# A two-layer transformer kernel: matmuls among the last transposes and logits, one-hot rows split anew between three engines, an earlier register load, and a wait in the tail

## The diff under test

Four edits, in the order of the program's time:

- **Turns and logits.** `transpose_xn` takes a number of fills, and puts one fill ahead of its second piece, one ahead of its third. `turn_xn3` of batches 2 and 3 asks for two. One more fill stands ahead of the logits of batch 2, and one ahead of those of batch 3. Together 6 fills more.
- **One-hot rows.** DVE builds 22 (was 21), POOL 4 (was 6), ACT 6 (was 5). `HOT_ORDER` is written anew, and 5 fills instead of 3 stand among its 32 matmuls.
- **Registers.** DVE signals `blk_e` by a semaphore of its own, `dve_first`. PE loads the two registers of blocks 0 and 1 on that signal, 3 fills follow, then PE waits for `dve_hot` and loads the packed word; 2 fills stand behind it. Of the 9 fills that stood ahead of the loads 3 are left.
- **Tail.** POOL writes one number (`last_mark`) behind its last scatter and signals `pool_last`; DVE waits for that after `first_rows(1)`, ahead of `first_rows(2)`.

```
-HOT_POOL = range(21, 27)
-HOT_ACT = range(27, 32)
+HOT_POOL = range(22, 26)
+HOT_ACT = range(26, 32)
...
+        last_mark = sb("last_mark", [1, 1])
...
@@ @block.gpsimd
             for k in range(NBLK - XR - 2, NBLK):
                 scatter(k)
+            g.memset(last_mark[:, :], 0.0).then_inc(pool_last, 1)
...
@@ @block.vector
-            step(v.tensor_copy(blk_e[:, :], m_kf[:, :]))
+            v.tensor_copy(blk_e[:, :], m_kf[:, :]).then_inc(dve_first, 1)
...
             for b in range(ACT_Y, NB):
                 first_rows(b)
+                if b == ACT_Y:
+                    v.wait_ge(pool_last, 1)
...
@@ @block.tensor
-            def transpose_xn(k, b, dst):
+            def transpose_xn(k, b, dst, fills=0):
                 for i in range(NI):
+                    if 0 < i <= fills:
+                        mm(bank[3], identb[:, :], wide(identb[:, :].unsqueeze(1), P, 4, P))
...
             fill(2, to=3)
-            turn_xn3(2)
+            turn_xn3(2, 2)
             expert_logits(1)
-            turn_xn3(3)
+            turn_xn3(3, 2)
+            fill(1, to=3)
             expert_logits(2)
+            fill(1, to=3)
             expert_logits(3)
             fill(3, to=3)
...
-                if n in HOT_ORDER[15:-8:4]:
+                if n in HOT_ORDER[7:-6:4]:
                     fill(1, to=3)
             ins.then_inc(pe_inv, 1)
             fill(3, to=3)
             pe.wait_ge(dve_src, 1)
-            fill(9, to=3)
+            fill(3, to=3)
...
             for e in range(E1):
                 pe.wait_ge(ld_dn[e], 16)
+            pe.wait_ge(dve_first, 1)
+            e = [pe.value_load(blk_e[0:1, k:k + 1], min_val=0, max_val=E1 - 1) * F1 for k in range(2)]
+            fill(3, to=3)
             pe.wait_ge(dve_hot, 1)
-            e = [pe.value_load(blk_e[0:1, k:k + 1], min_val=0, max_val=E1 - 1) * F1 for k in range(2)]
             e += experts(LOOP0)
+            fill(2, to=3)
             turn_xg(0, 0, first=True)
```

More of the change, by code:

```diff
@@ L69 @@
 RING_D = 4
-HOT_ORDER = [0, 1, 2, 3, 4, 5, 6, 7, 8, 21, 22, 27, 23, 9, 10, 28, 11, 12, 24, 13, 14, 29, 15, 25, 16, 17, 30, 18, 26, 19, 31, 20]
+HOT_ORDER = [0, 1, 2, 3, 4, 5, 6, 7, 22, 23, 26, 8, 9, 27, 10, 11, 12, 24, 28, 13, 14, 29, 15, 16, 25, 17, 18, 30, 19, 20, 31, 21]
 XR = 4
@@ L267, in two_layer_kernel @@
             sem(n) for n in ("pe_xg", "dve_xg", "pe_up", "act_gl", "dve_h", "pe_hT", "act_hT", "pe_y1", "dve_y1"))
-        act_bhot = sem("act_bhot")
+        pool_last = sem("pool_last")
+        act_bhot, dve_first = sem("act_bhot"), sem("dve_first")
         dve_posf, dve_bhot, dve_rhot, pool_rhot, act_rhot, act_dist, dve_src = (
@@ L1630, in values1, with turn_xn3 @@
                 ins.then_inc(pe_o1, 1)
-            def turn_xn3(b):
+            def turn_xn3(b, n=0):
                 if b >= 2:
                     pe.wait_ge(xT_ready, 3 * NB + b - 1)
-                transpose_xn(3, b, bank[XT3[b]])
+                transpose_xn(3, b, bank[XT3[b]], n)
             def expert_logits(b):
```

## The computation

```
x = x + _L0_xattn_ref(ctx, ctx, _layernorm(x), ...)    # 16 heads, exp feature maps
x = x + _L0_ffn_ref(_layernorm(x), ...)                # 8 small experts, top 2, dense
x = x + _L1_xattn_ref(_layernorm(x), ctx, ctx, mask, ...)
x = x + _L1_ffn_ref(_layernorm(x), ...)                # 8 large experts, top 2
```

```
router_logits = x @ gate_w.T
probs = softmax(router_logits); topw, sel = top_k(probs, 2); topw = topw / sum(topw)
gu = einsum('th,efh->etf', x, gate_up_w); gate, up = split(gu)
hact = up * gelu(gate)
expert_out = einsum('etf,ehf->eth', hact, down_w)
out = sum over the 2 chosen experts of topw * expert_out
```

## Baseline

| what | us |
|---|---|
| median of 3 runs (lowest, highest) | 347.83 (347.11, 348.79) |
| the profiled execution: its time | 350.48 |
| its span, first to last instruction | 348.7 |
| PE busy | 306.7 (88%) |
| DVE busy | 209.9 (60%) |
| ACT busy | 163.1 (47%) |
| POOL busy | 153.7 (44%) |
[...]

### Profiler output for the unedited kernel

The page is one execution under the profiler, slowest core; times in us unless marked ns, Lnnn a source line. Parts: engine busy times, 40 slices in busy tenths (PEclk is TensorE's granted clock), DMA queues, the critical chain, the costliest instruction groups (busy, mean ns, idle before and its releaser), DMA issues.

```text
span 348.7 us, 6227 instructions
## 1 busy us (share of the span) xinstructions
PE 306.7 (88%) x1939; PEld 209.0 (60%) x1940; DVE 209.9 (60%) x677; ACT 163.1 (47%) x268; POOL 153.7 (44%) x202
## 2 busy tenths in 40 slices
PE   7789898989798799899979968999899899899970
PEld 2344344546346465658868325878778778778760
DVE  5767855551768967786788884354353453454472
ACT  3567687466572563453354061343333333333352
POOL 5964799210120150111132076466566566566342
PEclk9999999999999999999998789999999999999996
DMA  7404240300000420000003001111111111112272
GB/s 225 126 2 149 65 157 4 123 1 5 1 2 0 144 98 1 3 0 2 0 2 121 0 2 53 30 37 44 45 38 39 45 38 41 41 38 43 57 269 100
DMA packets 9847, 19.08 MB, mean 55 GB/s; under 512 B 2400, under 2 KB 3776, under 8 KB 9824
## 3 DMA queue, kind: packets, MB, share of 16 engines
q1 hardware_dynamic: 7328, 13.67, 11.8%
q0 software_dynamic: 2496, 5.12, 5.5%
HBM read 13.99 MB, written 4.65 MB: 53 GB/s over the span
## 4 chain that ended last, share of the span: by engine, by line
PE 62%; DVE 16%; issue 10%; ACT 5%; POOL 4%; DMA 1%; SPq 0%; ACTq 0%; DVEq 0%; POOLq 0%
PE ps L1238 48%; PE ps L1746 7%; DVE stats L546 2%; ACT hhT L1205 2%; PE ps L1343 2%; PE ps L1721 2%; DVE mx L603 2%; DVE xn L558 2%; POOL r_hot L511 1%; PE ps L1246 1%; DVE x L795 1%; POOL rstd L378 1%; DVE hg L722 1%; DVE mv L549 1%; ACT xnT L1231 1%
## 5 line engine op out<-in xcount | busy, mean ns | idle before, releaser
L505 POOL DMA_INDIRECT y_dram<-yb,dst_row x36 | 35.6, 989 | 40.7 <-DVE yb L948 35.8
L377 POOL TENSOR_SCALAR rstd<-mv 128x4 f32<-128x4 f32 x16 | 3.8, 236 | 99.6 <-DVE mv L549 99.6
L1205 ACT ACTIVATE hhT<-ps 128x512 f32<-128x512 f32 x39 | 23.4, 599 | 48.9 <-PE ps L1746 48.9
L1238 PE MATMUL ps<-dnT,hhT 128*128 x312 | 42.6, 280 | 3.7 <-ACT hhT L1205 3.1
L1238 PEld LDWEIGHTS ps<-dnT,hhT 128*128 128x128 f32 x312 | 37.8, 191 | 10.1 <-issue 8.0
L496 POOL DMA_INDIRECT xg<-xn_dram,src_row x39 | 38.0, 975 | 12.8 <-issue 9.7
L1199 ACT ACTIVATE gl<-ps 128x512 f32<-128x512 f32 x39 | 23.3, 597 | 35.3 <-PE ps L1238 22.8
L603 DVE TENSOR_REDUCE mx<-ps 128x4 f32<-128x308 f32 x64 | 27.8, 474 | 19.9 <-PE ps L1238 19.2
L1075 ACT ACTIVATE ex<-ps 77x1024 f32<-77x1024 f32 x32 | 30.9, 1016 | 16.7 <-PE ps L1238 16.7
L1238 PE MATMUL ps<-uphi,xghi 128*128 x78 | 34.3, 440 | 4.8 <-issue 2.6
L934 DVE CAST xghi<-ps 128x128 fp32r<-128x128 f32 x39 | 11.3, 290 | 33.2 <-PE ps L1721 25.8
(11 more groups left out here) (234 smaller groups left out, 614.0 us busy)
## 6 DMA issues: line engine op xcount, KB each, us to landing
uplo<-in_up_dram SPq DMA_DIRECT2D x8, 512.0 KB, 4.5
dnT<-in_down_dram SPq DMA_DIRECT2D x8, 256.0 KB, 5.3
xn_dram<-xn SPq DMA_DIRECT2D x4, 256.0 KB, 2.3
xn<-y_dram SPq DMA_DIRECT2D x4, 256.0 KB, 2.9
xnT<-y_dram SPq DMA_DIRECT2D x4, 256.0 KB
out_dram<-x SPq DMA_DIRECT2D x4, 256.0 KB
x<-in_x_dram SPq DMA_DIRECT2D x3, 256.0 KB, 3.7
xg<-xn_dram,src_row POOLq DMA_INDIRECT x39
```

Source lines behind the costliest of these rows:

```text
L505: g.indirect_dma_start(y_dram, bass.IndirectOffsetOnAxis(ap=dst_row[:, k:k + 1], axis=0), yl[:, k - LAST_Y, :] if k >= LAST_Y else yb[:, k ...
L1205: s.activation(hhT[:, s_, :, :].rearrange("p c t -> p (c t)"), bank[4], ACT.Copy).then_inc(act_hT, 1)
L1238: return pe.matmul(out_, lhsT, rhs, start=start, stop=stop, skip_group_check=True)
```

## Forecast, written ahead of the run

A DVE-PE chain bounds the head, PE the blocks, POOL's DRAIN the end. Terms 1.2 + 0.44 + 1.0 + 1.5 = 4.1; between 346.4 and 343.7 for the median, the middle, 345.1, was forecast; range 343.2 to 347.8.

## Measured

New time over old: 0.9906, so faster.

The changed kernel takes 344.68 us (median, 344.65 to 344.70), the one before 347.57 beside it (347.11 to 348.79): a ratio of 0.9906, 95% interval 0.9882 to 0.9930. That is 2.9 us faster, where 345.1 was forecast. The profiled execution of the changed kernel took 344.65 with a span of 342.9, so it is like the others; that of the kernel before took 350.48 with a span of 348.7. I follow the 5.8 us between the two spans first, and then ask how much of it a typical run has.

What follows compares the result with a forecast made beforehand.

Steps and rivals of the forecast that it cites:

- The tail: Program end: with DVE waiting, the last scatter takes 1.06 instead of 2.84 us and the end comes 1.5 us earlier.
- SP's arm: Program end: SP, waiting for the last store, shifts by 1.5 us, from 345.5 to 347.0, and meets POOL's DRAIN.
- Chance events by their nature: The clock's 1.2 and the scatter's 1.5 us, 2.7 together, taken as things a typical run may not have.
- The turns: Logits of batches 2 and 3: added fills hold PE's clock, so DVE's maximum starts at 191.2 instead of 192.44, 1.2 us.
- if a typical run has neither: Case without the clock's fall and the stretched scatter: the median loses only the sure 1.44 us, giving 346.4.
- The one-hot rows: Rows ahead of `src_row`: the new split ends DVE's wait for PE's sum, so L902 starts 0.44 us earlier.
- The 0.4 us that were to hide the additional fills: One-hot matmuls: PE's sum is complete 0.4 us before DVE's own work, hiding two more fills.
- The registers: First block: with earlier register loads, block 0's transpose starts 3.0 instead of 4.0 us behind `src_row`, 1.0 gained.
- the gather is late in any case: Rival at the first block: the gather, not the loads, releases the transpose; registers give 0, time 346.1; chance 0.13.
- its excess of 2.65 us over the median: Whole run: the profiled 350.48 us lies 2.65 above the median, set beside the clock's 1.2 and the scatter's 1.5.
- The sure terms: One-hot rows and registers, 0.44 and 1.0 us, together 1.44, counted as gained in any typical run.
- An earlier start moves all of them by it: Block loop: blocks are bound by PE, so an earlier start moves all of them, and the tail, by the same time.

Runs made afterwards that it cites:

- no_tail: The changed kernel without the tail edit (no mark by POOL, no wait by DVE): 346.66 us, ratio 0.9976 against the kernel before.
- before_again: The kernel before with no edit, profiled and timed a second time: 347.70 us, ratio 0.9991.
- tail_alone: The kernel before with the tail edit only: 347.21 us, ratio 0.9983 against the kernel before.
- tail_alone_2: The kernel before with the tail edit only, run a second time, on chip 0: 348.46 us, ratio 0.9962 against the kernel before.
- no_turn_fills: The changed kernel without the six added fills among turns and logits: 344.58 us, ratio 0.9922 against the kernel before.
- after_again: The changed kernel with no edit, profiled and timed again on the same chip as some variants: 344.61 us, ratio 0.9900 against the kernel before.
- old_rows: The changed kernel with the old split of one-hot rows, their old order and 3 fills among the matmuls: 344.74 us, ratio 0.9901 against the kernel before.
- late_loads: The changed kernel with nine fills again ahead of the register loads, which wait for the packed word: 346.58 us, ratio 0.9974 against the kernel before.

## Afterwards

### Why the prediction was right, by its own steps

**The tail (1.5 predicted, 1.7 measured)** is the largest part and held in its mechanism. The scatter took 2.83 or 2.84 us in all three profiles without the wait (before, `no_tail`, `before_again`) and 0.97 in all eleven with it; the 6.5 us between POOL's last instruction and the DRAIN's end held. DVE's end moved by 1.07 behind the scatter, not 1.5, since its last three sums now follow each other (1.89 us) instead of waiting for ACT between them; so SP's arm had more room than I had given it. What failed is how I counted the term. "Chance events by their nature" is wrong for the scatter: it is in every run, and should have been counted whole.

The runs don't agree on what DVE's sums do to a scatter. The last one took 2.84 us beside them and 0.97 beside an idle DVE, while the one before it took 1.06 under the same 128x128 sums. How the stretch comes about, no run here shows.

The long scatter ends together with DVE's second 128x512 sum in each of the three profiles (342.06 and 342.07, 338.30 and 338.31, 338.63 and 338.65). Which of DVE's operations does it, and by what, was not isolated. ACT's scaling alone is ruled out, since it ran beside the short scatters too.

**The turns (1.2 predicted).** No run shows the term as it was summed: the sum to 191.2 starts at about 189.1 with the clock at 1.00, where the earlier trace rows have 0.50 from 189.0 on. In its place the changed kernel's profile shows the fill ahead of batch 2's logits at 188.96, the clock at 1.00 and DVE's maximum at 191.19. Against the first profile the gain was 1.15, against `before_again` -0.4. Counted from the last normalised piece to the maximum, the profiles without the fills give 3.78, 2.99, 2.80, 2.18 and 2.18 us (before, `tail_alone`, `tail_alone_2`, `before_again`, `no_turn_fills`), and seven with all of them 2.63 to 2.65. So the fills make this stretch steady, and on the mean of these five they buy about 0.15. The step "if a typical run has neither" was right for this term.

**The one-hot rows (0.44 predicted)** gave 0.39 and 0.59 up to `src_row`, within the bounds or 0.1 over. The 0.4 us that were to hide the additional fills were not always there. In `after_again`, where the clock fell at 203.8, `row_i` started 0.40 behind the start of `m_kf`; in the changed kernel's profile, where it fell at 202.3, PE's sum ended later and `row_i` started 0.57 behind it. That is most of the difference between 0.59 and 0.39. In the time `old_rows` shows 0.13.

**The registers (1.0 predicted)** gave 0.71 and 0.80. These are the gains at the first transpose. The order was as predicted, but five fills end 0.1 to 0.2 behind the gather, and the gather lands at 3.1 rather than at 2.85. The rival that the gather is late in any case was wrong as a cause (`late_loads`: 4.01 again) and right as the next bound.

**The state of the profiled execution.** I split its excess of 2.65 us over the median between the clock and the scatter. In fact it was the clock (1.6) and the blocks (1.8), and the second I had not seen, because nothing in a single profile tells it. The sure terms were 0.44 + 1.0, and 1.5 for the tail: 2.94, or 344.9. Counting half of the tail and half of the turns gave 345.1. One error too low and one too high nearly cancelled, which is luck and not method.

**"An earlier start moves all of them by it"** was too simple, and with it the sum of the "sure" terms. Four profiles have both, one or neither of the two edits at the rows and the loads. From DVE's maximum to the last scatter's start they took, in us:

| | loads late | loads early |
|---|---|---|
| old rows | 144.97 (`before_again`) | 143.90 (`old_rows`) |
| new rows | 144.33 (`late_loads`) | 143.80 (`after_again`) |

Each edit gives 0.64 (rows) or 1.07 (loads) by itself, and both together 1.17, where the prediction added up 0.44 + 1.0. About half a microsecond of the two is gained only once, as `old_rows` showed at the fifth block. With the 1.7 of the tail and the 0.15 of the turns that makes an estimate of 3.0, against 2.9 and 3.1 between the medians. (`late_loads` ran on chip 1, the others on chip 3; `no_turn_fills` on chip 1 took 143.73, as `after_again` does.) Profiles of the same head differ by up to 0.3 here (143.65 in `no_tail` on chip 1, 143.95 in the changed kernel), so the rows' 0.10 beside the early loads isn't distinguishable from nothing.

**What stays open.** The two runs of the tail alone gained 0.55 (not clear of noise) and 0.74 us where taking the tail out of the changed kernel cost 2.0. Both profiles have extra falls of the clock ahead of the first transpose, which explains these executions; why they should be more frequent there, or whether they are, isn't shown. So the tail's 1.7 is shown in each profile behind the last scatter's start, but no kernel that differs by it alone shows it at its full size in the median on one chip. Open too is why `no_tail` and `late_loads` reached the last normalised piece later than the others, where nothing was changed, and why the blocks differ by 1.8 us between groups of runs.

### What to carry to other kernels

Look past the chain of waits to what ends the program: here a DRAIN ran 5 us beyond it, and an instruction of the last engine that is stretched by 1.9 us lengthened the whole by nearly that. Take a second profile of the unchanged kernel before a term is called chance: a stretch that repeats to the hundredth is certain, one that moves (a clock that falls at 188.6 or at 191.0) is worth its mean and not its worst case. Read the gain of an earlier start some blocks on, not at the first one. And let the register loads of the first block wait for the first number that they need, up to the point where the gather lands.

### What the runs showed of the hardware

- POOL's DRAIN ended 6.4 to 6.5 us behind POOL's last instruction in all fourteen profiles, whether that was a scatter of 2.84 (three) or a memset right behind a scatter of 0.97 (eleven).
- The last scatter took 2.83 or 2.84 us with DVE's sums running and 0.97 with DVE idle, and ACT's scaling ran beside both.
- The granted clock of the same program falls at different places in different executions: 188.6 or 191.0 at the logits of the kernel before, at 17 us or not at all in a stretch with no edit, where it cost 1.5 us. From the first block's transpose to the last scatter's start it stayed at 1.00 in all fourteen profiles.
- A register load on PE took 0.30 to 0.50 us, and the three ahead of block 0's transpose started 0.65 to 0.95 us apart. They didn't wait for the fills issued before them to end: in `before_again` the loads started at 207.63, 208.49 and 209.14, and the twelfth of those fills at 208.89.
- A gather of one block, 1.25 us on POOL, let its reader start 3.13 us behind the table that it reads.
